# A graph network kernel on one core: weight loads on two queues, clears of the sums one stage earlier, and priming stores turned into increments

## The chip, the cores and the metric

The kernel runs on one core of one Trainium2 chip. The metric is the device time of one execution in microseconds; the median of three runs is compared. Times "in the trace" count from the first instruction of one profiled execution.

## The reference, cut to what matters

Inputs are x (100000 nodes by 64 features), 25000 edges (src, dst sorted by dst), 32 attributes per edge, and small weights.

```
h = relu(layernorm(x));  agg = segment_sum(h[dst], src)      # the first sums
x = x + (relu((agg + h) @ W1 + b1) @ W2 + b2)                # the first MLP
y = relu(layernorm(x))
for l in range(5):                                           # five edge layers
    h = leaky(y @ W1[l] + b1[l]) @ W2[l] + b2[l]
    e = leaky(edge_attr @ We1[l] + be1[l]) @ We2[l] + be2[l]
    y = layernorm(y + segment_sum(h[src] * e * dot_scale[l], dst) * res_w[l]) * ln_g[l] + ln_b[l]
out = x + y
```

## The kernel before, in words

The program has four stages one after another: `setup_edges`, `first_sums`, `first_mlp` and `layers`. Each stage is one block with a hand-written instruction list per engine: TensorE (PE), VectorE (DVE), ScalarE (ACT), GpSimd (POOL) and SyncE (SP). At the end of a block every engine drains and waits for all the others; a drain comes behind everything the engine has issued. Then SP clears the stage's semaphores, all meet once more, and the next block starts. `semaphores` (L274 to L289) does the clearing.

The work around the change:

- **`setup_edges`** (block at L343). SP copies dst and src into padded lists in DRAM (L348, L349), copies the edge attributes (L350, 3.1 MB), writes the padding (L352 to L355, after `filled` reaches 1), waits for both copies and the padding (L356, L357), and loads the list of targets twice, shifted by one (L359, L360: 100 partitions by 128 numbers, four loads), then pads the attributes (L362). DVE compares the two (L446), PE sums, and DVE and POOL read a flag and branch on it (L451, L394): for a sorted list, as here, the branch does nothing. DVE before that clears `wall` (L436, `wall_clear`), clears the part of `flags` that serves as a source of zeros (L437), and raises `filled` to 2 (L439). ACT waits for `wall_clear` and issues the 30 loads of `load_weights` (L519), in the order of the list at L501 to L516. Many of them are scattered: the biases, gains and shifts are read number by number (640 numbers for the bias b1, 320 for a half of the others).
- **`first_sums`** (block at L788). SP raises some 60 semaphores (L793) and issues ten list loads (L797 to L802), 100 partitions by 128 numbers each except for the ends. ACT loads its function table, waits for all ten (L887), and issues 16 clears of `agg_d`, the array of sums in DRAM (L890; each 128 partitions by 12,532 bytes). DVE waits for the same ten (L939), makes the edge lists with PE (to L962, semaphore `lists`), makes the search tables, waits for the weights (L996), and prepares products of the weights together with PE (`prepare_dve`, `prepare_pe`), which end with L764. Then comes a loop of 25 bodies, whose first DVE step is `front` (L1012 to L1035): it needs `srcbc`, loaded by SP (L813). SP, after `lists`, stores the flags (L804), then makes five priming stores into `e_d` (L806), waiting for each, waits for the copied attributes (L808), and only then starts the loads of the bodies. The priming stores exist because ACT's step `e_second(l)` waits for `e_out[l]` at 16 times the number of the body (L910), so a body waits for the store of the one before; the first body needs 16 there. The rows that they write are written again by the body 0 of each layer (L828). POOL gathers rows of x for up to four bodies ahead (L864) and adds the sums to `agg_d` (L858), for which it waits for all the clears (L853).
- **The bodies** are ordered by `staged` (L110), with bodies ahead of others by a fixed number; a body of one engine waits for semaphores of the others.

Of the kernel before, what the change touches and what calls it, by code (L numbers as in the profile page):

```python
# [20 lines left out]
P = 128  # L21
# [4 lines left out]
GRP = BE // 2  # L26
# [265 lines left out]
def setup_edges(nc, v):  # L292

    src, dst, ea = v["src"], v["dst"], v["ea"]
    src_d, dst_d, ea_d, agg_d = (v[k] for k in ("src_d", "dst_d", "ea_d", "agg_d"))
    ident, cen, avg, ceng, cenb = (v[k] for k in ("ident", "cen", "avg", "ceng", "cenb"))
    gcol, bcol, wall, wcur, rd, rds = (v[k] for k in ("gcol", "bcol", "wall", "wcur", "rd", "rds"))
    flags, PS, PS2 = v["flags"], v["PS"], v["PS2"]
    CH = 640
    with semaphores(nc, "") as sem, ExitStack() as ctx:  # L300
# [26 lines left out]
        filled = sem("filled")  # L327
# [9 lines left out]
        wall_clear = sem("wall_clear")  # L337
# [7 lines left out]
        @block.sync  # L345
        def _(sp):

            sp.dma_start(dst_d[1:E + 1].rearrange("(a b) -> a b", a=8), dst.rearrange("(a b) -> a b", a=8)).then_inc(copied, 16)  # L348
            sp.dma_start(src_d[1:E + 1].rearrange("(a b) -> a b", a=8), src.rearrange("(a b) -> a b", a=8)).then_inc(copied, 16)  # L349
            sp.dma_start(ea_d[0:E, :].rearrange("(a b) f -> a (b f)", a=100), ea.rearrange("(a b) f -> a (b f)", a=100)).then_inc(ea_copied, 16)  # L350
            sp.wait_ge(filled, 1)
            sp.dma_start(dst_d[E + 1:EP + 2].rearrange("(a b) -> a b", a=1), v_pad := padi[0:1, :]).then_inc(padded, 16)  # L352
            sp.dma_start(src_d[E + 1:EP + 2].rearrange("(a b) -> a b", a=1), v_pad).then_inc(padded, 16)
            sp.dma_start(dst_d[0:1].rearrange("(a b) -> a b", a=1), prec[:]).then_inc(padded, 16)
            sp.dma_start(src_d[0:1].rearrange("(a b) -> a b", a=1), prec[:]).then_inc(padded, 16)  # L355
            sp.wait_ge(copied, 32)  # L356
            sp.wait_ge(padded, 64)  # L357
            for h in (0, 1):
                sp.dma_start(cur[:, h, :], dst_d[1 + h * EP // 2:1 + (h + 1) * EP // 2].rearrange("(q j) -> q j", j=P)).then_inc(rows_in, 16)  # L359
                sp.dma_start(prv[:, h, :], dst_d[h * EP // 2:(h + 1) * EP // 2].rearrange("(q j) -> q j", j=P)).then_inc(rows_in, 16)  # L360
            sp.wait_ge(filled, 2)
            sp.dma_start(ea_d[E:EP, :].rearrange("(a b) f -> a (b f)", a=100), flags[0:100, 0:(EP - E) // 100 * EF]).then_inc(ea_copied, 16)  # L362

        @block.scalar
        def _(act):
            act.wait_ge(wall_clear, 1)
            load_weights(act, v, v["weights_in"])

        @block.gpsimd
        def _(pool):  # L370
# [119 lines left out]
            nc.tensor.matmul(PS[0][0:1, 0:1], gtm[:, 0:1], v["onesc"][0:HT, 0:1], start=True, stop=True).then_inc(total, 1)  # L490


def load_weights(act, v, weights_in):


    rd, gcol, bcol, wall = (v[k] for k in ("rd", "gcol", "bcol", "wall"))

    def column(w):
        return w.rearrange("l p -> p l")

    loads = [(rd[:, 0, :], v["res_w"].rearrange("(o l) -> o l", o=1).to_broadcast([P, L])),  # L501
             (rd[:, 1, :], v["dot_scale"].rearrange("(o l) -> o l", o=1).to_broadcast([P, L])),
             (wall[:, :, W2_C:W2_C + F], v["w2"].rearrange("l p f -> p l f")),
             (wall[:, :, BIAS_C], column(v["b1"]))]
    for h in (0, 1):
        half = slice(h * F, (h + 1) * F)
        loads += [(wall[half, :, W1_C:W1_C + HID], v["w1"].rearrange("l p f -> p l f")),
                  (wall[h * EF:(h + 1) * EF, :, E1_C + h * F:E1_C + (h + 1) * F], v["we1"].rearrange("l p f -> p l f")),
                  (wall[F + h * EF:F + (h + 1) * EF, :, E1_C + h * F:E1_C + (h + 1) * F], v["we1"].rearrange("l p f -> p l f")),
                  (wall[half, :, E2_C + h * F:E2_C + (h + 1) * F], v["we2"].rearrange("l p f -> p l f")),  # L510
                  (gcol[half, :], column(v["ln_g"])), (bcol[half, :], column(v["ln_b"]))]
        loads += [(wall[half, :, BIAS_C + c], column(b)) for c, b in ((1, v["be1"]), (2, v["b2"]), (3, v["be2"]))]
        loads += [(v["w10"][half, :], v["l0w1"]), (v["b20"][half, :], v["l0b2"].rearrange("(p o) -> p o", o=1))]
    loads += [(v["w20"][:], v["l0w2"]), (v["b10"][:], v["l0b1"].rearrange("(p o) -> p o", o=1)),
              (wall[:, L - 1, G_C:G_C + F], v["ln_g"][L - 1:L, :].to_broadcast([P, F])),
              (wall[:, L - 1, B_C:B_C + F], v["ln_b"][L - 1:L, :].to_broadcast([P, F]))]  # L516
    assert len(loads) == LOADS
    for to, of in loads:
        act.dma_start(to, of, allow_slow_non_contiguous=True).then_inc(weights_in, 16)  # L519


def first_sums(nc, v):

    x, agg_d, src_d, dst_d, ea_d, e_d, flag_d = (v[k] for k in ("x", "agg_d", "src_d", "dst_d", "ea_d", "e_d", "flag_d"))
    ident, tril, spare, epsc, flags = (v[k] for k in ("ident", "tril", "spare", "epsc", "flags"))
# [7 lines left out]
    agg_zeroed = v["agg_zeroed"]  # L533
    CLEARS = v["CLEARS"]
    with semaphores(nc, "fs_") as sem, ExitStack() as ctx:
# [16 lines left out]
        junk = sb("fs_junk", [P, ET // 2, 3, P])  # L552
# [45 lines left out]
        raw_in = sem("raw_in")  # L598
# [191 lines left out]
        @block.sync  # L790
        def _(sp):
            for k in body_sems:
                sp.sem_inc(s[k], CREDIT)  # L793
            for h in (0, 1):
                lo, hi = h * EP // 2, (h + 1) * EP // 2
                for k, of, o in (("src", src_d, 1), ("cur", dst_d, 1), ("prv", dst_d, 0)):
                    sp.dma_start(raw[k][:, h, :], of[lo + o:hi + o].rearrange("(q j) -> q j", j=P)).then_inc(raw_in, 16)  # L797
            lo, hi = 2, EP // 2 + 2
            sp.dma_start(raw["nxt"][0:HT - 1, 0, :], dst_d[lo:hi - P].rearrange("(q j) -> q j", j=P)).then_inc(raw_in, 16)
            sp.dma_start(raw["nxt"][HT - 1:HT, 0, 0:P - 1], dst_d[hi - P:hi - 1].rearrange("(q j) -> q j", q=1)).then_inc(raw_in, 16)  # L800
            sp.dma_start(raw["nxt"][HT - 1:HT, 0, P - 1:P], dst_d[0:1].rearrange("(q j) -> q j", q=1)).then_inc(raw_in, 16)
            sp.dma_start(raw["nxt"][:, 1, :], dst_d[hi:hi + EP // 2].rearrange("(q j) -> q j", j=P)).then_inc(raw_in, 16)  # L802
            sp.wait_ge(lists, 1)
            sp.dma_start(flag_d.rearrange("(h q j) -> q h j", h=2, j=P), rowf["flag"][:]).then_inc(flags_out, 16)  # L804
            for l in range(L):
                sp.dma_start(e_d[l], junk[:].rearrange("p k m c -> p (k m c)")[:, 0:GRP]).then_inc(e_out[l], 16)  # L806
                sp.wait_ge(e_out[l], 16)
            sp.wait_ge(ea_copied, 32)  # L808

            def load(b):  # L810
                sp.wait_ge(s["eqs"], b.older)
                sp.wait_ge(s["over"], b.older)
                sp.dma_start(srcbc[:, b.u, :], src_d[bass.ds(b.i * BE + 1, BE)].rearrange("(o e) -> o e", o=1).to_broadcast([P, BE])).then_inc(src_in[b.u], 16)  # L813
                sp.wait_ge(s["ea_turned"], b.older)
                for a, lo in ((0, b.i * GRP), (1, EP - GRP - b.i * GRP)):
                    sp.dma_start(ean[:, b.u].rearrange("p (k a) f -> p a k f", a=2)[:, a],
                                 ea_d[bass.ds(lo, GRP), :].rearrange("(k p) f -> p k f", p=P)).then_inc(ea_in[b.u], 16)

            def load_rows(b):
                for h in (0, 1):  # L820
                    sp.wait_ge(s[f"seen{h}"], b.prev)
                    for q, tile, n in node_tiles(b, h):
                        sp.dma_start(XS[0:n, q], x[bass.ds(tile * BN, n * NB), :].rearrange("(p g) f -> p g f", g=NB)).then_inc(xs_in[q], 16)

            def store_e(b):
                for l in range(L):
                    sp.wait_ge(s[f"e2_{l}"], b.now)
                    sp.dma_start(e_d[bass.ds(b.i + l * BODIES, 1)].rearrange("o p c -> (o p) c"), E2[:, l, :]).then_inc(e_out[l], 16)  # L828

            staged(sp, BODIES, (1, load), (0, load_rows), (0, store_e))  # L830
            sp.wait_ge(flags_out, 16)
            sp.wait_ge(agg_zeroed, 16 * CLEARS)
            for l in range(L):
                sp.wait_ge(e_out[l], 16 * (BODIES + 1))
# [49 lines left out]
        @block.scalar  # L884
        def _(act):
            nc.scalar.preload_act_table_set(ACT_SET)
            act.wait_ge(raw_in, 16 * 10)  # L887
            agg_v = agg_d.rearrange("a f -> (a f)").rearrange("(c p b) -> c p b", c=CLEARS, p=P)
            for c in range(CLEARS):
                act.dma_start(agg_v[c], flags[:, 0:v["ZEROS"]]).then_inc(agg_zeroed, 16)  # L890

            def eat_set(b):
                act.wait_ge(s["ea_turned"], b.now)
# [1157 lines left out]
```

## Time and profile before

| | us |
|---|---|
| median of 3 runs | 3712.14 (3709.14 to 3714.44) |
| the profiled execution, its time | 3720.06 |
| its span, first to last instruction | 3718.3 |
| PE / DVE / ACT / POOL busy in the span | 2457.9 / 2471.9 / 2004.3 / 2062.5 |
| first body of the first sums starts on DVE at | 113.76 |
| the last add of the first sums starts on POOL at | 841.5 |

The page gives shares over the whole execution, of which the changed stretch is the first 3%. The timeline view gives start, length, engine, line and operation of each instruction or run of equal instructions; an engine's name with a q (ACTq, SPq) marks its instruction sequencer, and a DMA row there is the time that issuing took, not the transfer. In brackets stand the idle time before and what ended it. The DMA view counts packets and bytes of each queue in a stretch: q1 is SP's queue, q10 is ACT's, q0 is POOL's.

### The profile page before, as it was taken

How to read it: one execution, taken by the hardware profiler on the slowest of the kernel's cores; microseconds unless marked ns; L12 is line 12 of the kernel's file. 1: busy time of each engine (PE TensorE's matmuls, PEld its weight loads, DVE VectorE, ACT ScalarE, POOL GpSimd, SP SyncE). 2: the span in 40 equal slices, each digit the busy share in tenths (PEclk: the TensorE clock that was granted, in tenths of full speed). 3: DMA queues.
4: the chain of work that ended last, by engine and by line, in shares of the span. 5: the costliest groups of instructions: out<-in, count | busy, mean ns of one | idle time of the engine just before them, and what ended most of it. 6: DMA issues, size and time to landing. Idle time of an engine off the chain costs nothing.

```text
span 3718.3 us, 56392 instructions
## 1 busy us (share of the span) xinstructions
PE 2457.9 (66%) x11786; PEld 1312.0 (35%) x11786; DVE 2471.9 (66%) x9881; ACT 2004.3 (54%) x5224; POOL 2062.5 (55%) x2017
## 2 busy tenths in 40 slices
PE   3776777666998366667587775787757775444433
PEld 2433344332443133333244442444434443111111
DVE  3656666665777378878599995989869996322322
ACT  0222222224666388888477884877758785222222
POOL 3477777750000777776255543555355552777776
PEclk9988888878999578888799997999879997555555
DMA  7644454436775233333333332333233332111210
GB/s 285 194 122 116 120 138 120 118 82 200 253 255 197 82 115 117 128 120 113 105 103 121 115 101 89 111 113 121 84 99 121 121 112 98 60 57 59 64 54 22
DMA packets 285728, 446.50 MB, mean 120 GB/s; under 512 B 111955, under 2 KB 122551, under 8 KB 283444
## 3 DMA queue, kind: packets, MB, share of 16 engines
q1 hardware_dynamic: 191480, 374.78, 30.4%
q0 software_dynamic: 80000, 36.56, 6.4%
q10 hardware_dynamic: 14096, 33.75, 2.4%
q14 instruction: 133, 1.09, 0.1%
q8 instruction: 19, 0.31, 0.0%
HBM read 267.98 MB, written 202.86 MB: 127 GB/s over the span
## 4 chain that ended last, share of the span: by engine, by line
DVE 21%; PE 15%; ACT 13%; issue 10%; POOL 4%; DMA 3%; DVEq 0%; POOLq 0%; ACTq 0%; SPq 0%
DVE ly_WT L1964 6%; ACT ly_NS L1787 4%; ACT ly_NS L1779 3%; PE banks L1631 3%; DVE ly_t_st L1918 3%; POOL ly_X L1562 2%; POOL ly_ST L1575 2%; DVE ly_tn_st L1946 2%; PE banks L1706 2%; DMA ly_ST<-st_d,ly_gi 2%; PE bank L1661 2%; DVE ly_WT L1982 2%; ACT ly_ST L1766 1%; PE banks L1638 1%; PE banks L1612 1%
## 5 line engine op out<-in xcount | busy, mean ns | idle before, releaser
L1575 POOL DMA_INDIRECT ly_ST<-st_d,ly_gi x800 | 864.5, 1081 | 586.4 <-issue 306.4
L1562 POOL DMA_INDIRECT ly_X<-x_d,ly_gi x400 | 413.6, 1034 | 127.7 <-issue 127.4
L858 POOL DMA_INDIRECT agg_d<-fs_sums,fs_addi x200 | 330.8, 1654 | 148.6 <-issue 70.1
L1964 DVE TENSOR_REDUCE ly_WT<-ly_SQ 125x10 f32<-125x640 f32 x400 | 325.0, 812 | 119.7 <-ACT ly_SQ L1808 118.6
L1631 PE MATMUL banks<-ly_XT,wcur 64*128 64x512 f32 x500 | 184.0, 821 | 223.1 <-ACT ly_XDT L1744 223.1
L1684 PE MATMUL banks<-rhs,ly_TT 64*125 64x320 f32 x1600 | 329.9, 516 | 0.0
L1612 PE MATMUL banks<-ident,ly_ST 128*128 128x128 f32 x500 | 104.1, 346 | 296.7 <-DMA ly_ST<-st_d,ly_gi 272.5
L1918 DVE BATCH_NORM_STATS2 ly_t_st<-bank 128x6 f32<-128x64 f32 x1000 | 143.1, 215 | 223.2 <-PE bank L1661 223.1
L1808 ACT ACTIVATE ly_SQ<-banks 125x640 f32<-125x640 f32 x400 | 276.8, 693 | 22.9 <-PE banks L1684 19.8
L864 POOL DMA_INDIRECT flags<-in_x_dram,fs_gi x200 | 214.4, 1072 | 69.2 <-issue 50.2
L1779 ACT ACTIVATE ly_NS<-bank,ly_t_nb,ly_t_rs 128x64 f32<-128x64 f32 x800 | 248.7, 443 | 0.0
L1787 ACT ACTIVATE ly_NS<-bank,ly_t_nb,ly_t_rs 128x64 f32<-128x64 f32 x800 | 245.9, 406 | 0.0
L1586 POOL DMA_INDIRECT out_dram<-ly_XD,ly_li x200 | 198.3, 991 | 72.4 <-issue 65.0
L1887 DVE SCALAR_TENSOR_TENSOR ly_MSG<-banks,wcur,ly_E 128x512 f32<-128x512 f32 x125 | 93.8, 750 | 182.6 <-PE banks L1640 182.5
L1555 POOL COPY ly_gi<-srci 128x8 int32 (+1 forms) x25 | 6.0, 241 | 361.0 <-SPq L1494 360.9
L1183 PE MATMUL bank<-eat,wall 64*128 64x512 f32 x150 | 106.9, 799 | 147.1 <-ACT fs_E L911 147.1
L1638 PE MATMUL banks<-ly_XT,wcur 128*128 128x512 f32 x250 | 173.7, 783 | 41.0 <-ACT ly_HB L1749 33.8
L1684 PEld LDWEIGHTS banks<-rhs,ly_TT 64*125 64x125 f32 x1600 | 157.3, 211 | 123.0 <-issue 104.5
L1739 ACT ACTIVATE ly_XT<-banks,wcur 128x512 f32<-128x512 f32 x25 | 19.5, 778 | 330.3 <-PE banks L1612 307.5
L1612 PEld LDWEIGHTS banks<-ident,ly_ST 128*128 128x128 f32 x500 | 78.4, 181 | 337.3 <-DMA ly_ST<-st_d,ly_gi 310.9
L1749 ACT ACTIVATE ly_HB<-banks,wcur 128x1024 f32<-128x1024 f32 x125 | 139.3, 1114 | 86.8 <-PE banks L1631 86.8
L1704 PE MATMUL banks<-wrow,ly_SST 48*125 48x512 f32 x200 | 122.8, 696 | 83.4 <-ACT ly_SST L1831 83.4
(348 smaller groups left out, 6487.0 us busy)
## 6 DMA issues: line engine op xcount, KB each, us to landing
ly_ST<-st_d SPq DMA_DIRECT2D x100, 512.0 KB, 5.7
st_d<-ly_NS SPq DMA_DIRECT2D x77, 512.0 KB, 6.2
e_d<-fs_E SPq DMA_DIRECT2D x125, 256.0 KB
ly_E<-e_d SPq DMA_DIRECT2D x125, 256.0 KB, 8.1
st_d<-ly_NS SPq DMA_DIRECT2D x25, 1024.0 KB, 7.3
out_dram<-ly_ON SPq DMA_DIRECT2D x102, 250.0 KB
agg_d<-flags ACTq DMA_DIRECT2D x16, 1566.5 KB, 30.3
ly_XN<-x_d SPq DMA_DIRECT2D x100, 250.0 KB
```

The lines of the kernel that those rows point to most:

```text
L858: pool.indirect_dma_start(out=agg_d, out_offset=bass.IndirectOffsetOnAxis(ap=addi[:, b.u, k:k + 1], axis=0), in_=sums[:, b.u, k, :], in_of ...
L864: pool.indirect_dma_start(out=G[:, b.w, k, :], out_offset=None, in_=x, in_offset=bass.IndirectOffsetOnAxis(ap=gi[:, b.w, k:k + 1], axis=0) ...
L1562: pool.indirect_dma_start(out=X1[:, b.w, k, :], out_offset=None, in_=x1_d, in_offset=bass.IndirectOffsetOnAxis(ap=gi[:, b.w, k:k + 1], axi ...
L1575: pool.indirect_dma_start(out=ST[:, b.w, k, :], out_offset=None, in_=st_rows, in_offset=bass.IndirectOffsetOnAxis(ap=gi[:, b.w, k:k + 1], ...
L1612: last = nc.tensor.transpose(IN[:, k * P:(k + 1) * P], ST[:, b.w, 2 * k:2 * k + 2, :].rearrange("p a f -> p (a f)"), ident[:])
L1631: last = nc.tensor.matmul(PS2[:, a * GRP:(a + 1) * GRP], wcur[a * F:(a + 1) * F, W1_C:W1_C + HID], XT[a * F:(a + 1) * F, b.u, :], start=Tr ...
L1684: last = nc.tensor.matmul(NODES[q % 2][0:CP, a * GRP:a * GRP + LEAD], TT[a * F:(a + 1) * F, b.w, q * CP:(q + 1) * CP], rhs[a * F:(a + 1) * ...
L1779: last = nc.scalar.activation(NS[:, b.u, ET + g, :], BACK_DST[:, g * F:(g + 1) * F], ACT.Identity, bias=t1["nb"][:, g:g + 1], scale=t1["rs ...
L1787: last = nc.scalar.activation(NS[:, b.u, g, :], BACK_SRC[:, g * F:(g + 1) * F], ACT.Identity, bias=t1["nb"][:, ET + g:ET + g + 1], scale=t ...
L1808: nc.scalar.activation(SQ[:, q % 2], NODES[q % 2][0:CP, :].rearrange("p (a c) -> p a c", a=2)[:, :, 0:LEAD], ACT.Square).then_inc(sn[f"sq{ ...
L1918: last = nc.vector.bn_stats(t1["st"][:, g, :], BACK_DST[:, g * F:(g + 1) * F])
L1964: nc.vector.tensor_reduce(WT[:, b.u, 2 * q:2 * q + 2, :, 0], SQ[:, q % 2].rearrange("p a (l f) -> p a l f", f=F), AX.X, ALU.add).then_inc( ...
```

## The change

- `load_weights` takes an engine and a part. ACT issues the loads of the list with even places, SP those with odd places, 15 each. SP does so in `setup_edges` behind the padding stores and ahead of its waits for the copies.
- The 16 clears of `agg_d` move from the start of ACT's list in `first_sums` to the end of ACT's list in `setup_edges`, behind its 15 weight loads and a wait for `filled` at 2.
- The five priming stores and the waits for them become five increments of the same semaphores by 16.

```diff
             sp.dma_start(src_d[0:1].rearrange("(a b) -> a b", a=1), prec[:]).then_inc(padded, 16)
+            sp.wait_ge(wall_clear, 1)
+            load_weights(sp, v, v["weights_in"], 1)
             sp.wait_ge(copied, 32)
             sp.wait_ge(padded, 64)
...
             act.wait_ge(wall_clear, 1)
-            load_weights(act, v, v["weights_in"])
+            load_weights(act, v, v["weights_in"], 0)
+            act.wait_ge(filled, 2)
+            agg_v = agg_d.rearrange("a f -> (a f)").rearrange("(c p b) -> c p b", c=v["CLEARS"], p=P)
+            for c in range(v["CLEARS"]):
+                act.dma_start(agg_v[c], flags[:, 0:v["ZEROS"]]).then_inc(v["agg_zeroed"], 16)
...
-    for to, of in loads:
-        act.dma_start(to, of, allow_slow_non_contiguous=True).then_inc(weights_in, 16)
+    for to, of in loads[part::2]:
+        eng.dma_start(to, of, allow_slow_non_contiguous=True).then_inc(weights_in, 16)
...
             for l in range(L):
-                sp.dma_start(e_d[l], junk[:].rearrange("p k m c -> p (k m c)")[:, 0:GRP]).then_inc(e_out[l], 16)
-                sp.wait_ge(e_out[l], 16)
+                sp.sem_inc(e_out[l], 16)
             sp.wait_ge(ea_copied, 32)
...
             nc.scalar.preload_act_table_set(ACT_SET)
-            act.wait_ge(raw_in, 16 * 10)
-            agg_v = agg_d.rearrange("a f -> (a f)").rearrange("(c p b) -> c p b", c=CLEARS, p=P)
-            for c in range(CLEARS):
-                act.dma_start(agg_v[c], flags[:, 0:v["ZEROS"]]).then_inc(agg_zeroed, 16)
```

## Rows read from the trace of the kernel before

**Rows 1.** The page: span, and the sizes of the clears.
```profile
span 3718.3 us, 56392 instructions
...
agg_d<-flags ACTq DMA_DIRECT2D x16, 1566.5 KB, 30.3
```

**Rows 2.** Timeline of DVE, end of the preparation and start of body 0.
```profile
98.59 0.68 DVE L764 COPY wrow<-banks 48x512 f32<-48x512 f32 x1 [0.99 <-PE banks L670]
99.20 0.36 DVE L1012 COPY fs_sc<-srcf 128x8 f32<-128x8 f32 x1
113.76 0.28 DVE L1018 TENSOR_SCALAR fs_eq<-srcbc,fs_sc 128x128 f32<-128x128 int32 x1 [14.20 <-issue]
```

**Rows 3.** Timeline of SP's sequencer, 50 to 110 us: flag store, priming stores, first body load.
```profile
50.75 0.31 SPq L804 DMA_DIRECT2D flag_d<-rowf_flag  x1
51.10 1.32 SPq L806 DMA_DIRECT2D e_d<-fs_junk  x1
...
70.47 0.35 SPq L806 DMA_DIRECT2D e_d<-fs_junk  x1
...
80.63 0.33 SPq L806 DMA_DIRECT2D e_d<-fs_junk  x1
...
90.33 0.33 SPq L806 DMA_DIRECT2D e_d<-fs_junk  x1
...
99.99 0.33 SPq L806 DMA_DIRECT2D e_d<-fs_junk  x1
...
109.69 0.34 SPq L813 DMA_DIRECT2D srcbc<-src_d  x1
```

**Rows 4.** Timeline of DVE and ACT from the block's start to the lists.
```profile
31.21 1.28 ACT L886 ACT_TABLE_LOAD   x1 [31.21 <-PEq L285]
31.23 0.25 POOL L838 IOTA se_places<- 128x128 f32 x1 [27.92 <-POOLq L285]
31.71 1.76 DVE L937 MEMSET flags<- 128x2048 f32 x1 [10.39 <-PEq L285]
...
40.10 29.20 ACTq L890 DMA_DIRECT2D agg_d<-flags  x16
40.10 0.29 DVE L940 CAST rowf_src<-raw_src 100x256 f32<-100x256 int32 x1 [6.57 <-DMA raw_nxt<-dst_d]
```

**Rows 5.** Timeline of ACT's sequencer, the weight loads, first and last of 30.
```profile
6.33 0.39 ACTq L519 DMA_DIRECT2D rd<-in_L_gnn_res_w_dram  x1
...
8.53 5.08 ACTq L519 DMA_DIRECT2D wall<-in_L_gnn_W_dram  x1
13.64 2.24 ACTq L519 DMA_DIRECT2D wall<-in_L_gnn_We_dram  x3
...
29.34 0.45 ACTq L519 DMA_DIRECT2D wall<-in_L_gnn_ln_b_dram  x1
```

**Rows 6.** Timeline of SP's sequencer in both blocks, loads of the lists.
```profile
4.45 0.24 SPq L355 DMA_DIRECT2D src_d<-prec  x1
16.07 0.28 SPq L359 DMA_DIRECT2D cur<-dst_d  x1
...
17.28 0.34 SPq L360 DMA_DIRECT2D prv<-dst_d  x1
...
35.12 0.29 SPq L797 DMA_DIRECT2D raw_src<-src_d  x1
...
38.35 0.28 SPq L802 DMA_DIRECT2D raw_nxt<-dst_d  x1
```

**Rows 7.** The clears by source line, and their issuing in 53 to 56 us.
```profile
L890 ACTq DMA_DIRECT2D agg_d<-flags x16: 356/1284/4073, 40.1 to 65.3; - x16
...
53.83 7.29 ACTq L890 DMA_DIRECT2D agg_d<-flags  x2
```

**Rows 8.** Stretches: us, busy by engine, clock, DMA share, GB/s.
```profile
20.00:28.00 8.00, 0.19 (x2) 0.09 (x2) 0.99 (x3) 0.00 (x0) 0.00 (x0) 1.00 0.33 49
36.00:40.00 4.00, 0.00 (x0) 0.00 (x0) 0.00 (x0) 0.00 (x0) 0.00 (x0) 1.00 0.37 102
40.00:44.00 4.00, 2.03 (x11) 2.03 (x12) 3.12 (x9) 0.00 (x0) 0.00 (x0) 1.00 0.84 348
...
70.00:80.00 10.00, 8.97 (x63) 6.90 (x62) 2.11 (x5) 0.00 (x0) 7.49 (x9) 1.00 1.02 408
...
108.00:110.00 2.00, 0.00 (x0) 0.00 (x0) 0.00 (x0) 0.00 (x0) 0.00 (x0) 1.00 0.62 261
```

**Rows 9.** Packets in 56 to 60 us: the flag store beside the clears.
```profile
q10 hardware_dynamic: 137, 1.52, 91.6%
q1 hardware_dynamic: 131, 0.13, 9.5%
```

**Rows 10.** Packets in 36 to 40 us: the list loads alone.
```profile
q1 hardware_dynamic: 884, 0.41, 36.9%
```

**Rows 11.** Timeline of the flag check in the first block, DVE.
```profile
20.01 0.42 DVE L446 TENSOR_TENSOR gt<-prv,cur 100x256 f32<-100x256 int32 x1 [9.51 <-DMA prv<-dst_d]
...
21.18 0.15 DVE L449 CAST unsorted_i<-banks 1x1 int32<-1x1 f32 x1 [0.28 <-PE banks L490]
```

**Rows 12.** Source line of the adds of the sums (25 bodies), POOL.
```profile
L858 POOL DMA_INDIRECT agg_d<-fs_sums,fs_addi x200: 1552/1628/3275, 137.7 to 841.5; - x100
```

More of the change, by code:

```diff
@@ L490, in _, with load_weights @@
             nc.tensor.matmul(PS[0][0:1, 0:1], gtm[:, 0:1], v["onesc"][0:HT, 0:1], start=True, stop=True).then_inc(total, 1)
-def load_weights(act, v, weights_in):
+def load_weights(eng, v, weights_in, part):
     rd, gcol, bcol, wall = (v[k] for k in ("rd", "gcol", "bcol", "wall"))
```

## The prediction

> **What bounds the kernel now.** The page first: a span of 3718.3 us, of which the change touches only the beginning, and 16 clears of 1566.5 KB, 25.66 MB [rows 1]. So the question is one time: when does the loop of the first sums start, and is all behind it shifted by the same amount? The timeline of DVE answers the first half. DVE ends its preparation at 99.20 and copies a column by 99.56; then it stands idle 14.20 us until 113.76 [rows 2]. The timeline of SP says why: the load of `srcbc` that body 0 needs is issued at 109.69, behind five priming stores issued at 51.10, 70.47, 80.63, 90.33 and 99.99, each waiting for the one before [rows 3]. A store of 256 KB alone would not take 10 us; the clears fill the queues beside it: 408 GB/s and a DMA share of 1.02 in 70 to 80 us, and only in 108 to 110 does it fall to 261 GB/s [rows 8].
>
> Behind 113.76 the loop is a chain of bodies (POOL adds from 137.7 to 841.5 [rows 12]), the later stages are blocks behind it, and no row shows slack that could swallow a later start. I take a shift of the start as a shift of the end. Before it, the start is a chain too. The list loads land and DVE starts on them at 40.10 [rows 4]; from there to 99.56 it is 59.5 us of DVE and PE work, with no wait for a large transfer. The list loads are issued from 35.12, just after the first block ends. What ends that block is ACT: its last weight load is issued at 29.34 and takes 0.45, and the other engines, long idle (POOL 27.92 us, DVE 10.39), go on at 31.2 [rows 4, 5]. From the end of ACT's issuing, 29.8, to SP's first list load, 35.12 [rows 6], are 5.3 us of drain, clearing of semaphores and increments, which stay.
>
> **The priming stores.** Removed are five DMAs of 256 KB, 1.3 MB, and their waits; added are five increments. Their price: the 60 increments ahead of the list loads fit between 31.2 and 35.1, under 0.07 us each, so 0.3 us, hidden 50 us ahead of the first use. SP then issues the body loads some 10 us behind the list loads' landing, and `srcbc` lands long before DVE wants it. The whole idle time of 14.2 us goes: **-14.2**. PE's first body step also waited for a load and comes free with it. Late next is DVE's own preparation, so the landing of the lists, R, now sets the start. The start after the change is R + 59.5, against 113.8: even is R = 54.3.
>
> **The weights on two queues.** ACT's first four loads go in 2.2 us, the fifth takes 5.08, until 13.6, and the other 25 end at 29.8: 16.2 us, 0.65 each [rows 5]. The first four have 128 + 128 + 640 + 640 rows; ACT stalls with these 1536 queued, beside the copy of the attributes. With every second load (128, 640, 320, 160 rows, ...) five get in ahead of the stall, and ten are left at 13.6: ACT is done at 13.6 + 6.5 = 20.1, or somewhat before; I take **19.8**. Bounds: no stall gives 6.3 + 15 x 0.65 = 16.1; no gain at all gives 29.8. SP runs the other 15 in the same time, behind its padding stores (4.45) and ahead of the target loads, which move from 16.07 [rows 6] to about 20.
>
> **The clears, one block earlier.** Their issuing is not free. It took ACT 29.20 us, 40.10 to 69.30 [rows 4]: 1.28 us in the median, and up to 4.07 once the queue is full; the two at 53.83 took 7.29 together [rows 7], about the drain time of a clear (1.6 MB at 408 GB/s is 3.9 us). In `first_sums` nothing waited for that. In `setup_edges` ACT's drain stands behind it, and the block can't end before: 19.8 + 29.2 = 49.0 in place of 29.8. SP's list loads start at 49.0 + 5.3 = **54.3** in place of 35.1. ACT's table load (1.28 us [rows 4]) moves along; ACT has no other work in this stretch.
>
> Is ACT the last at the drain? The four target loads are issued at about 20 to 21.6, beside the first clears. They have 100 rows each; the flag store of the same 100 partitions shows how such rows fare: in 56 to 60 us q1 moved 131 packets and q10 137, one for one [rows 9]. One packet of a clear takes its DMA engine 0.47 us (137 packets over 4 us on 16 engines). If 100 rows spread over ten engines, ten each, four loads are 40 turns, 19 us. The flag store also came late: issued at 50.75 it was still going in 56 to 60. With 4.5 us for that, the loads land at about 46. From there DVE needs 1.3 us to the flag [rows 11] and a branch: 49 at most. So both roads end at about 49; ACT's is the firmer.
>
> **The list loads beside the clears.** They are moved from an empty queue (102 GB/s in 36 to 40 [rows 8]) into the clears' middle. There are ten, eight with about 100 rows: 80 turns per engine if ten engines share them, 50 if all sixteen do. Issued from 54.3, first packets at 58.8. When do the clears end? From 19.8: 0.6 us until they flow (40 to 44 has 348 of 408 GB/s [rows 8]), 25.66 MB at 408 GB/s, 62.9 us, and some 95 small packets per engine at 27 ns (884 packets in 36.9% of 64 us [rows 10]), 2.5 us: 85.8. The same working for the kernel before, with priming stores and gathers, 3.2 + 2.6 us, gives 109.4 against the fall seen in 108 to 110. From 58.8 to 85.8 are 57 turns of 0.47. So with 80 turns the loads are not through when the clears end, and the last 23 take 0.6 us; with 50 they end at 82.3. Landing adds 1.5 (38.35 + 0.28 to 40.10 [rows 4, 6]). R = 84 to 88; 100 has no divisor among 11 to 16, so I take ten engines and **R = 88**. A block that ends some us earlier or later changes R little: the end of the clears holds it.
>
> **The sum.** R moves from 40.1 to 88: +47.9. Less the idle time, 14.2: **+33.7 us**. Against the profiled execution's own time, 3720.06, that is 3753.8; it is 7.9 us above the median of the runs shown, so I put the same difference on the median: 3712.1 + 33.7 = **3746**. What it gains later, 3 us less of DMA and gathers of POOL that no longer meet the clears, lies in idle time.
>
> **The rivals.**
>
> *Nothing holds and nothing disturbs (faster).* If ACT's drain does not wait for issuing, or the queue takes all 16 clears at once, and the list loads pass the clears at their ordinary pace, the block ends by the target loads: 20 + 3.9 to landing + 2.9 = 27 in place of 29.8, and R = 37. That is -2.9 - 14.2 = -17: 3695. For it: it is the only thing in which the 14.2 us gain is whole. Against it: rows 7 (issuing stalls at 3.8 us each) and rows 4 (everyone waited for ACT's issuing). It decides from R under 54.3. Chance 0.06.
>
> *Only the issuing holds (same).* The block ends at 49, but ten small list loads get through in their usual 5.0 us: R = 59.3, +5.0, 3717. Against it: one for one in rows 9, and 10 us for each priming store. Chance 0.07.
>
> *The second queue brings nothing (slower still).* If the weights' 0.65 us each is the pace of the DMA engines and not of the sequencer, two queues take as long as one: clears from 29.8, R = 98, +43.6, 3756. Against it: the DMA share was 0.33 in 20 to 28 us [rows 8], the engines were two thirds idle, and SP's loads at 16.07 to 17.6 took about 0.35 each beside ACT's. Chance 0.15. The Trainium skill, page "DMA: Bandwidth & Descriptors", section "Issuing engines are not separate DMA queues", has the rule for this: DMAs of all engines end on the same 16 DMA engines and interleave, and a second issuing engine saves only time on the sequencer. By that rule, too, the clears and the list loads meet on the same engines, whoever issued them.
>
> *The forecast*, clears from 16 to 22 and R from 82 to 91 (+28 to +37, 3740 to 3749): chance 0.70. The last 0.02 is for a part of the shift that comes back in the loop.
>
> **How the numbers follow.** The range takes the forecast and the rival above it, and leaves out the two below, 0.13: 3734 (the list loads at a better rate than one for one, clears without the stall: R = 76) to 3758. About 0.2%, 7.4 us, is what a measurement of this kernel can tell from no change. Faster by more: 0.06. Within: 0.07. Slower: 0.87.
>
> **What would show it.** In the profile after: ACT's weights end near 20 and its clears run for 29 us from there; ACT's table load comes near 50 and not at 31; the list loads are issued near 54; DVE's first cast of the lists comes near 88 and not near 60; no priming stores; DVE goes from L764 to L1018 without idle time, near 148. The forecast is wrong if the cast comes before 54, or if ACT's drain ends before its clears are issued, or if POOL's last add is not later than 841.5 by as much as the start.

## The result and the profile after

The changed kernel takes 3747.28 us (median of 4 runs, 3745.32 to 3751.18), the kernel before beside it 3713.29 (4 runs, 3709.14 to 3714.48): ratio 1.0095, 95% interval 1.0079 to 1.0111. That is 34 us slower (29 to 41 by the interval); forecast were 33.7.

The profile shows where they lie. First ACT's and SP's sequencers in the timeline of the changed kernel (start, time to issue, engine, line; lines left out at the dots: first and last weight load of ACT, its clears and its table load, then SP's first target load, its list loads, the flag store and the first body load):

```profile
6.33 0.40 ACTq L525 DMA_DIRECT2D rd<-in_L_gnn_res_w_dram  x1
...
20.25 0.45 ACTq L525 DMA_DIRECT2D wall<-in_L_gnn_ln_g_dram  x1
20.74 28.60 ACTq L373 DMA_DIRECT2D agg_d<-flags  x16
50.75 1.28 ACT L891 ACT_TABLE_LOAD   x1 [50.75 <-PEq L285]
...
20.51 0.32 SPq L361 DMA_DIRECT2D cur<-dst_d  x1
...
54.60 0.30 SPq L803 DMA_DIRECT2D raw_src<-src_d  x1
54.96 1.20 SPq L803 DMA_DIRECT2D raw_cur<-dst_d  x1
...
64.85 1.03 SPq L808 DMA_DIRECT2D raw_nxt<-dst_d  x1
98.09 0.31 SPq L810 DMA_DIRECT2D flag_d<-rowf_flag  x1
98.82 0.36 SPq L818 DMA_DIRECT2D srcbc<-src_d  x1
```

These answer to [rows 3 to 6]. ACT is through its weights at 20.7 and not 29.8, but then issues clears for 28.60 us, and the table load, the first thing that ACT does in the next block, comes at 50.75 and not at 31.21. SP's list loads start at 54.60 and not at 35.12. The body load comes at 98.82, 11 us after the lists landed, with no priming store ahead of it.

DVE, in the same view: target loads landed, list loads landed, end of the preparation, body 0.

```profile
36.01 0.43 DVE L452 TENSOR_TENSOR gt<-prv,cur 100x256 f32<-100x256 int32 x1 [25.51 <-DMA prv<-dst_d]
...
87.44 0.29 DVE L941 CAST rowf_src<-raw_src 100x256 f32<-100x256 int32 x1 [34.38 <-DMA raw_nxt<-dst_d]
...
145.92 0.68 DVE L770 COPY wrow<-banks 48x512 f32<-48x512 f32 x1 [0.99 <-PE banks L676]
146.53 0.15 DVE L1013 COPY fs_sc<-srcf 128x8 f32<-128x8 f32 x1
146.72 0.29 DVE L1019 TENSOR_SCALAR fs_eq<-srcbc,fs_sc 128x128 f32<-128x128 int32 x1
```

The 14.20 us of idle time of [rows 2] are gone, as the change meant: the last row follows the one before without a wait. But DVE now stands idle 34.38 us for the list loads, which had landed at 40.10. Body 0 starts at 146.72 in place of 113.76, 33.0 later.

The stretches (us, busy by engine, clock, DMA share, GB/s) show the end of the clears, and the packets of 60 to 84 us what the list loads got beside them:

```profile
56.00:60.00 4.00, 0.00 (x0) 0.00 (x0) 0.00 (x0) 0.00 (x0) 0.00 (x0) 1.00 1.00 419
80.00:84.00 4.00, 0.00 (x0) 0.00 (x0) 0.00 (x0) 0.00 (x0) 0.00 (x0) 1.00 0.94 396
84.00:86.00 2.00, 0.00 (x0) 0.00 (x0) 0.00 (x0) 0.00 (x0) 0.00 (x0) 1.00 0.53 198
86.00:88.00 2.00, 0.00 (x0) 0.00 (x0) 0.56 (x3) 0.00 (x0) 0.00 (x0) 1.00 0.05 13
```
```profile
q10 hardware_dynamic: 887, 9.84, 96.7%
q1 hardware_dynamic: 558, 0.26, 3.7%
```

The clears run out at 84 to 86, and the list loads land just behind: of their 884 packets some 300 were left at 84, and 203 went in the one microsecond from 85. On 16 engines q10 moved 887 / 24 / 16 = 2.3 packets per us and engine; q1, if on ten engines, 558 / 24 / 10 = 2.3: one for one.

And the source line of the adds, which answers to [rows 12]:

```profile
L863 POOL DMA_INDIRECT agg_d<-fs_sums,fs_addi x200: 1552/1626/2182, 169.0 to 874.5; - x100
```

The last add is 33.0 us later than before, as body 0 is: the loop swallows nothing. (The two profiled spans differ by 25.3 us only, 3743.6 and 3718.3; from the last add to the end it is 2869.1 and 2876.8. In the other profiled kernels, which are the same from there on, this stretch runs from 2864.3 to 2875.0: scatter. The profiled execution of the kernel before was 6.8 us above its median, that of the changed kernel 2.0 below, so the medians are the better measure of the whole.)

### The profile page after: what moved, and what is told of

Its sections match the earlier page's. It is cut to its first block, busy times and chain, and to the rows that moved or that the text cites. A ratio compares the mean times of both kernels' runs of the same rounds, so it can differ in the third digit from the quotient of the medians.

```text
span 3743.6 us, 56391 instructions
## 1 busy us (share of the span) xinstructions
PE 2448.0 (65%) x11786; PEld 1301.7 (35%) x11786; DVE 2467.9 (66%) x9881; ACT 2001.0 (53%) x5224; POOL 2069.7 (55%) x2017
## 4 chain that ended last, share of the span: by engine, by line
DVE 21%; ACT 14%; PE 13%; issue 10%; POOL 5%; DMA 3%; DVEq 0%; POOLq 0%; ACTq 0%; SPq 0%
DVE ly_WT L1965 6%; ACT ly_NS L1788 4%; ACT ly_NS L1780 3%; PE banks L1632 3%; DVE ly_t_st L1919 3%; POOL ly_X L1563 3%; DVE ly_tn_st L1947 2%; DMA ly_ST<-st_d,ly_gi 2%; POOL ly_ST L1576 2%; DVE ly_WT L1983 2%; PE banks L1707 1%; PE bank L1662 1%; ACT ly_ST L1767 1%; PE banks L1639 1%; PE banks L1641 1%
## 5 line engine op out<-in xcount | busy, mean ns | idle before, releaser
L1705 PE MATMUL banks<-wrow,ly_SST 48*125 48x512 f32 x200 | 121.3, 688 | 85.8 <-ACT ly_SST L1832 85.8
```

## The experiments

Theory: the increments and the weights gain; the moved clears cost, because their issuing holds the first block and because the list loads must take turns with them (one row of a list load, then one packet of a clear, on each DMA engine). The rivals name one of these two costs, or neither.

**e1, the clears put back** (the changed kernel with this edit, shortened).

```diff
-            act.wait_ge(filled, 2)
-            agg_v = ...
-            for c in range(v["CLEARS"]):
-                act.dma_start(agg_v[c], ...)            # in setup_edges
+            act.wait_ge(raw_in, 16 * 10)
+            agg_v = ...
+            for c in range(CLEARS):
+                act.dma_start(agg_v[c], ...)            # in first_sums
```

> The changed kernel with one part undone: the 16 clears stand again in first_sums, behind the wait for the list loads; weights on two queues and the increments stay. My theory (the moved clears alone cost, twice: their issuing holds the first block, and they hold the list loads): the first block ends near 27, the list loads are issued near 32.4 and land at 37, body 0 starts on DVE at 97 without idle time: 17 us faster than the kernel before, ratio 0.9954. Rival (the idle time that the priming stores left is not to be had, since the loads of body 0 then meet the same clears): body 0 starts no earlier than 111, 3 us faster, ratio 0.999.

Measured: 3694.09, ratio 0.9949 (0.9936 to 0.9963). The timeline of DVE:

```profile
38.38 0.29 DVE L941 CAST rowf_src<-raw_src 100x256 f32<-100x256 int32 x1 [6.48 <-DMA raw_nxt<-dst_d]
...
97.90 0.29 DVE L1019 TENSOR_SCALAR fs_eq<-srcbc,fs_sc 128x128 f32<-128x128 int32 x1
```

Body 0 starts at 97.90 without idle time, 15.9 us earlier than before. The rival falls: the loads of body 0 do meet the clears, but are there in time on DVE. So two of the three edits together are a gain, and the third turns it into a loss: from e1 to the changed kernel body 0 moves by 48.8 us. The end does not gain all of it: the last add came at 832.1 on POOL, 9.4 us earlier than before and not 15.9; more on this behind f3.

**e2, the increments alone** (the five priming stores and waits become `sp.sem_inc(e_out[l], 16)`, nothing else).

> The kernel before with the increments alone. My theory: list loads land at 40.1 as before, body 0 starts at 99.6 in place of 113.8: 14.2 us faster, ratio 0.9962. Rival (body 0's loads wait among the clears): within 3 us of the kernel before.

Measured: 3701.96, ratio 0.9969 (0.9957 to 0.9981), 11 us. Body 0 starts at 99.72 by the timeline, 14.0 earlier, as worked out; the first add on POOL is at 125.4 and not 137.7, 12.3 earlier, the last at 831.6, 9.9 earlier.

**e3, the clears alone** (in `setup_edges` behind all 30 weight loads; priming stores kept).

> The kernel before with the clears moved into the first block, behind all 30 weight loads on ACT; priming stores stay. My theory: clears from 29.8, issued by 59, list loads issued at 64.3 and landed at about 98, when the clears end; the priming stores then meet no clears and cost nothing; body 0 at about 157: 43 us slower, ratio 1.0116. Rival (only the issuing holds, the list loads pass the clears): landed at 69, body 0 at 129, 15 us slower, ratio 1.004.

Measured: 3753.04, ratio 1.0104 (1.0088 to 1.0119). The sequencers, and DVE:

```profile
29.89 27.48 ACTq L371 DMA_DIRECT2D agg_d<-flags  x16
58.79 1.28 ACT L890 ACT_TABLE_LOAD   x1 [58.79 <-PEq L285]
...
62.70 0.29 SPq L801 DMA_DIRECT2D raw_src<-src_d  x1
...
94.73 0.29 DVE L940 CAST rowf_src<-raw_src 100x256 f32<-100x256 int32 x1 [33.62 <-DMA raw_nxt<-dst_d]
...
105.73 10.19 SPq L810 DMA_DIRECT2D e_d<-fs_junk  x5
117.66 0.34 SPq L817 DMA_DIRECT2D srcbc<-src_d  x1
```

The issuing again holds the block, and the list loads land at 94.7, 65 us behind the first clear, as in the changed kernel (87.4 - 20.7 = 66.7). The rival's 69 is out. And the priming stores, 49 us long among the clears [rows 3], take 10 us without them, and the body load goes out 36 us before DVE needs it: the idle time at body 0 was the clears' doing too. Body 0 starts at 154.3.

**e4, the clears beside the list loads, with nothing held** (as e1, with this line taken out: the clears are issued at the start of `first_sums`).

```diff
-            act.wait_ge(raw_in, 16 * 10)
```

> As e1, but the clears are issued at the start of first_sums, without the wait for the list loads: no block has to wait for their issuing, only the list loads meet them. My theory: first block ends at 27, list loads issued from 32.4 beside clears that run from 28.6 to 94; at one turn per clear packet, 80 turns on ten engines of 0.47 us plus 4.5 us, they land at about 76, not at the clears' end; body 0 at 136, 22 us slower than before, ratio 1.006. Rival (only the hold of the block costs): landed at 37, body 0 at 97, 17 us faster, ratio 0.9954. Second rival (the list loads get through only when the clears have ended): landed at 95, body 0 at 155, 41 us slower.

Measured: 3734.51, ratio 1.0059 (1.0043 to 1.0074). DVE's timeline, and the packets of 40 to 70 us:

```profile
76.96 0.29 DVE L940 CAST rowf_src<-raw_src 100x256 f32<-100x256 int32 x1 [45.55 <-DMA raw_nxt<-dst_d]
```
```profile
q10 hardware_dynamic: 1110, 12.31, 97.6%
q1 hardware_dynamic: 700, 0.32, 3.7%
```

Landed at 77, issued from 32.95: 44 us where 5 are enough on an empty queue. Both rivals fall: the loads are not unharmed (37), nor do they wait for the end of the clears, whose packets here end between 92 and 94 us; they land when their turns are through. 1110 packets of q10 in 30 us on 16 engines are 2.3 per us and engine, 700 of q1 on ten engines as many. The two costs come apart: putting the clears beside the list loads moves their landing from 38.4 (e1) to 77.0; putting them into the earlier block moves it another 10.5, to 87.4, since the hold lets the list loads start only at 54.6, too late to be through before the clears are.

**e7, the same bytes in smaller packets** (e4 with one number changed, measured in one run).

```diff
-        CLEARS = 16
+        CLEARS = 52
```

> The same as e4 (clears beside the list loads, no block waits for them), with 52 clears of 3856 bytes a partition in place of 16 of 12532: the same bytes in smaller packets. My theory (the DMA engines take turns packet by packet, so a list load's row waits for one clear packet): a turn falls from 0.47 to 0.15 us, 80 turns to 12 us; the list loads land at 48 to 52 in place of 77, body 0 at 108 to 112. Rival (the clears take the bandwidth as such, whatever the size of their packets): landed at 77 as in e4.

Measured: 3709.39 in one run. DVE's timeline, and the packets of 38 to 44 us:

```profile
48.78 0.29 DVE L940 CAST rowf_src<-raw_src 100x256 f32<-100x256 int32 x1 [17.01 <-DMA raw_nxt<-dst_d]
```
```profile
q10 hardware_dynamic: 626, 2.14, 90.5%
q1 hardware_dynamic: 455, 0.21, 12.3%
```

Landed at 48.8 in place of 77.0, while the DMA engines were as busy with clears as in e4 (393 GB/s in these 6 us, 421 in e4's 40 to 70). q1 now moves 455 / 6 = 76 packets per us in place of 23. So it is not bandwidth that the list loads lacked, 0.4 MB in all, but turns: each of their rows waited for about one packet of a clear, 12,532 bytes in e4 and 3856 here. (Not exactly one: here it is 7.6 packets of q1 per us and engine, on ten, to 6.5 of q10 on 16.)

**e5, half of the clears in the first block**: 8 stay where the changed kernel has them, the other 8 stand in `first_sums` behind the wait for the list loads.

> The changed kernel, but only 8 of the 16 clears in the first block; the other 8 stand in first_sums behind the list loads. My theory (the end of the clears ahead of them sets when the list loads land): the 8 clears are issued by 29 and drained by 54; the block ends by its second road, the target loads beside the clears (landed at 36 as in the changed kernel), near 39; list loads issued at 44.5, landed at about 57; body 0 at 116: 3 us slower than before, ratio 1.001. Rival (only the block's hold costs): landed at 49.5, body 0 at 109, 5 us faster, ratio 0.9987.

Measured: 3717.27, ratio 1.0008 (0.9997 to 1.0019); body 0 at 118.5, 4.7 later than before. The time is as expected, the way to it not quite:

```profile
44.54 0.43 DVE L452 TENSOR_TENSOR gt<-prv,cur 100x256 f32<-100x256 int32 x1 [34.04 <-DMA prv<-dst_d]
...
49.84 1.76 DVE L942 MEMSET flags<- 128x2048 f32 x1 [3.99 <-PEq L285]
...
59.06 0.29 DVE L945 CAST rowf_src<-raw_src 100x256 f32<-100x256 int32 x1 [7.40 <-DMA raw_nxt<-dst_d]
```

The target loads landed at 44.5, not at 36 as in the changed kernel; so ACT's issuing, over by 29, did not hold the block, the target loads did, to 48. The list loads, issued from 53.20, when the 8 clears had all but run out, needed 6 us; so this run does not test the expectation that the clears' end sets their landing. Why the target loads came 8.5 us later than in the changed kernel is seen in part: there SP's first one was issued at 20.51 and ACT's first clear at 20.74, here at 21.15 and 20.79, and in 22 to 24 us SP's queue moved 0.11 MB there and 0.03 MB here, before the clears took their turns. That the order decides it is not shown; no run changes the order alone.

**e9 and f1, the split of the weights alone**, and **e6, f2, f3, a better version.** e9 is e1 with the priming stores kept. e6 is e1 with SP's weight loads behind the target loads and fewer of them (against e1, with comments put in here):

```diff
-            sp.wait_ge(wall_clear, 1)
-            load_weights(sp, v, v["weights_in"], 1)      # ahead of the target loads
...
+            sp.wait_ge(wall_clear, 1)
+            load_weights(sp, v, v["weights_in"], (2,))   # behind them: every third load
...
-            load_weights(act, v, v["weights_in"], 0)
+            load_weights(act, v, v["weights_in"], (0, 1))
```

> The kernel before with the weights on two queues and nothing else changed. My theory: the first block ends some 1.8 us earlier, the list loads land at 38.4, everything up to body 0 moves by as much: 1.8 us faster, ratio 0.9995. Rival (the split is worth more than the start shows, as the medians of e1 and e2 would have it, 3694.1 against 3702.0): 8 us faster, ratio 0.998.

> A candidate for the best: e1 with the target loads ahead of SP's weight loads, and 20 weight loads on ACT, 10 on SP. My theory: target loads issued at 16 and landed at 20, ACT and SP through their weights at about 24.5, block ends there, list loads landed at 35 in place of 38.4: body 0 at 94.5, 3.5 us better than e1, ratio to before 0.994. Rival (the second queue only moves work, ACT's 20 loads end as late as e1's drain): the same as e1.

e9: 3710.89, ratio 0.9983 (0.9974 to 0.9992), though body 0 had moved by 1.2 us only (112.58). e6: 3696.01, ratio 0.9949 (0.9935 to 0.9962), body 0 at 94.19. One says that the split is worth more than its start, the other that 3.7 us of start are worth nothing; so both ran again on one chip, beside e1:

> The split alone once more, since e9 measured 6 us where its start moved by 1.2 us. Theory (the start's shift is all there is, the rest was scatter between runs): ratio 0.9995 or so, interval with 1.000 in it. Rival (the split changes something later in the program as well): ratio 0.998 again, interval below 1.

> e1 once more, beside the candidate on the same chip: ratio to before 0.9957 by the start's shift of 15.9 us; 0.9949 as e1 measured.

> The candidate (e6) beside e1 on the same chip. Theory (a start earlier by 3.7 us is an end earlier by as much): 3 to 4 us below f2, ratio to before 0.9947 if f2 has 0.9957. Rival (gains of this size drown, or come back in the loop, where the clears meet the first bodies): the same as f2.

f1, the split alone: 3715.22, ratio 0.9994 (0.9985 to 1.0003). f2, e1 again: 3703.58, 0.9966 (0.9954 to 0.9978). f3, the candidate: 3697.41, 0.9949 (0.9936 to 0.9961). The split alone makes no measurable difference; e9's excess did not come again, and what made it is not known. The candidate is 6 us under e1 on the same chip, each of its 5 runs below each of e1's 6, with body 0 at 94.5 against 97.2. It is 19 us below the kernel before, and some 54 below the changed one (ratios 0.9949 and 1.0095). e1's first ratio, 0.9949, is as low; only the set in which both ran parts the two.

The start explains 2.7 of these 6 us. The rest lies in the loop. From body 0 on DVE to the last add on POOL it took 727.7 us in the kernel before and 727.8 in the changed one, 728.0 and 729.7 in the candidate (e6, f3), but 731.9 in e2 and 734.2 and 735.7 in e1 and f2. About 2 us go before the first add, in all five of these (25.6 to 26.2 us from body 0, 23.9 before). What takes the rest in e2, e1 and f2 is not known, and these are single profiled executions; the remaining kernels lie between 723.9 and 730.8. So in the traces of e1, f2 and e2 the earlier start was not passed on whole, while the later start of the changed kernel was.

## Why the prediction was right, point by point

- **The idle time at body 0 goes, -14.2.** Right: none is left in the changed kernel, and e2 shows body 0 14.0 earlier with this edit alone.
- **ACT ends its weights at 19.8.** Measured 20.7. The stall came at the fifth load, 8.80, and again in the two loads behind it (3.25 and 3.43 us in all); the last ones went at 0.65 as before. SP needed until 20.4. The rival "the second queue brings nothing" (29.8) is out.
- **The issuing holds the block to 49.0; list loads from 54.3.** Measured 49.3 and 54.60. The step carries most of the argument, and e3 repeats it without the rest: the target loads had landed at 19.9 there, ACT issued clears from 29.89 for 27.48 us, and the list loads came at 62.70.
- **The target loads as a second road, 46 to 49.** They landed at 36.0 in the changed kernel, 10 us earlier than the 46 forecast, and at 44.5 in e5. The term was too large, and harmless here only because the other road was longer.
- **One for one with clear packets; R, the landing of the list loads, = 88.** Measured 87.44, and from there to body 0 59.3 (59.5 forecast). The rate, 2.3 packets per us and engine, is a turn of 0.43 us and not 0.47, and it holds in e4 with no hold in play; e7 shows that the size of the packet sets it. [rows 9] did not show this rule as the prediction read it: 131 packets with 0.13 MB are 1 KB each, so the flag store (rows of 512 bytes, 100 partitions) was mixed there with the first priming store (2048 bytes, 128 partitions), and 131 to 137 counted all engines together. The rule was right, the row was weak evidence for it.
- **The clears end at 85.8.** They did, between 85 and 86, partly by luck. They started 0.9 us later than taken and slowly (189 GB/s in 20 to 24 us, beside the last weight and target loads), and then ran at 422 to 433 GB/s between 24 and 40 us where the prediction took 408 throughout; the two misses cancel. And this end is what R hangs on: with ten engines the list loads had some 26 rows each left at 85, 23 by the forecast.
- **SP's issuing of the list loads.** What I did not foresee is that it slows down too, from 0.34 to 1.2 us a load; it took 11 us in place of 3.5, and was hidden by the turns.
- **The shift of the start is the shift of the end.** +33.0 at body 0, +33.0 at the last add, +34 in the medians. The sum was 33.7. (It does not hold as well for e1 and e2, above.)
- **The rival that only the issuing holds** (R = 59.3, +5.0) falls with e4, where nothing is held and 22 us are lost. The faster rival needed R under 54.3.

That 100 rows spread over ten DMA engines was taken without a row for it, and the trace doesn't tell the engine of a packet. But counts beside loads of 128 partitions speak for it. In e1, 60 to 100 us, SP's queue held the loads of the bodies, all of 128 partitions:

```profile
q10 hardware_dynamic: 1323, 14.71, 89.6%
q1 hardware_dynamic: 1320, 0.71, 5.8%
```

There it is one for one in the sum over all engines. Beside the list loads it is 558 to 887 in the changed kernel and 700 to 1110 in e4, 0.63 both times, and 10 of 16 is 0.625.

## What to carry to other kernels

A transfer that is issued earlier because nothing waits for it is not free: its issuing can hold whatever stands behind it on its engine, a block's end above all, and while it drains, every small load that others do wait for takes its turn behind it. Put large background transfers behind the last small load of the critical path, and if they must run beside small ones, count the rows of the small ones on one DMA engine and multiply by the time of one large packet (here 80 by 0.43 us, 34 us, where the list loads alone take 5). When the start of a loop waits, ask which transfer filled the queue; here the priming stores took 49 us only because of the clears.

## What the runs showed of the hardware

- SP's issuing slows down while ACT's clears fill the queues, for DMAs that follow each other directly: 0.34 us a list load alone, 1.2 beside the clears, although ACT had been through with issuing for 5 us in the changed kernel (issuing over at 49.34; the slow loads begin at 54.96). The first of each series took 0.3, and so did the priming stores of [rows 3] that came 10 us apart.
- A load can stall in issuing far longer. In e1 SP's sequencer, on the loads of bodies 0 and 1 among the clears, and in e5 the end of ACT's clears and the same load:

```profile
49.75 0.95 SPq L814 DMA_DIRECT2D srcbc<-src_d  x1
50.76 2.73 SPq L817 DMA_DIRECT2D ean<-ea_d  x2
53.95 13.45 SPq L814 DMA_DIRECT2D srcbc<-src_d  x1
67.60 17.69 SPq L817 DMA_DIRECT2D ean<-ea_d  x2
85.50 22.87 SPq L824 DMA_DIRECT2D flags<-in_x_dram  x4
```
```profile
59.06 8.31 ACTq L895 DMA_DIRECT2D agg_d<-flags  x8
74.56 13.47 SPq L818 DMA_DIRECT2D srcbc<-src_d  x1
```

In e1 the load of 13.45 us went on at 67.4, about when ACT's last clear did (68.3), as if ACT's stalled issuing held it. e5 speaks against that: there it took 13.47 us from 74.56 on, 7 us after ACT had issued its last clear (67.37). Among the small packets of e7 the same load took 1.74 us, and 0.37 in the changed kernel, where the clears were over. A queue of SP's own that is full and drains by turns fits all four; no run tests it by itself. What the stalls cost at the end: PE waited 4.1 us for `ean` at body 0 of e1, and the first add came 13.6 us earlier than before where body 0 had come 15.9 earlier.

- Small packets are no burden to the stream beside them: in the changed kernel the DMA engines moved 424 GB/s in 42 to 54 us with the clears alone, and 426 in 60 to 80 with the list loads' packets among them.
- Medians of the kernel before were 3713.3, 3716.1 and 3716.6 in three sets, and one kernel measured 0.9983 and 0.9994 in two sets, with intervals that overlap only from 0.9985 to 0.9992: 0.1% is about what a set can shift.
